# Two group-normalised depthwise convolutions: a few small statistics operations change their engine

**Profiler page.** One profiled execution on the slowest core, in us unless ns is written; L12 is line 12 of the kernel. 1 busy time (PEld: TensorE's weight loads), 2 busy tenths in 40 slices (PEclk: granted clock), 3 DMA queues, 4 the chain that ended last, 5 costly groups with the idle time before them and its releaser, 6 DMA issues.

```text
span 3095.1 us, 76496 instructions
## 1 busy us (share of the span) xinstructions
PE 2856.5 (92%) x28676; PEld 1816.6 (59%) x28676; DVE 2803.7 (91%) x5372; ACT 2160.3 (70%) x3969; POOL 2185.4 (71%) x2322
## 2 busy tenths in 40 slices
PE   4789999999999999999999999999999999999996
PEld 2456666656656566556666666556566565566664
DVE  6769999989999999999999999999999999999985
ACT  4657767767777777677777777777767767777771
POOL 5657767767777767777777777777777776777773
PEclk9889999999999999999999999999999999999998
DMA  8998888878888888888888888888888888888866
GB/s 244 235 236 244 227 233 230 246 210 241 235 234 225 230 231 236 230 237 234 231 225 238 235 229 235 231 226 234 234 234 238 224 232 232 236 226 236 237 176 179
DMA packets 966561, 712.45 MB, mean 230 GB/s; under 512 B 102958, under 2 KB 904750, under 8 KB 966126
## 3 DMA queue, kind: packets, MB, share of 16 engines
q1 hardware_dynamic: 511534, 383.52, 45.7%
q10 hardware_dynamic: 405504, 201.38, 22.3%
q0 software_dynamic: 49152, 122.65, 16.1%
HBM read 259.73 MB, written 220.81 MB: 155 GB/s over the span
## 4 chain that ended last, share of the span: by engine, by line
DVE 30%; POOL 21%; DMA 16%; issue 13%; PE 11%; ACT 5%; ACTq 2%; SPq 1%; DVEq 0%; POOLq 0%
DMA BT<-H 16%; POOL H L654 15%; PE PS L751 6%; DVE H L478 6%; DVE X L495 6%; DVE BT L518 6%; DVE BN L487 5%; PE PS L784 4%; POOL H L676 3%; POOL BT L668 3%; ACT Z L568 3%; ACT H L565 2%; ACTq L579 2%; DVE X L459 1%; DVE TMP L428 1%
## 5 line engine op out<-in xcount | busy, mean ns | idle before, releaser
L751 PE MATMUL PS<-H,BAND 128*128 128x512 f16 x6912 | 1575.8, 387 | 19.3 <-POOL H L676 11.0
L751 PEld LDWEIGHTS PS<-H,BAND 128*128 128x128 f16 x6912 | 1019.2, 150 | 552.7 <-issue 109.5
L784 PE MATMUL PS<-BT,BAND 118*32 118x512 f16 x21504 | 1265.6, 391 | 57.2 <-issue 35.6
L676 POOL TENSOR_TENSOR H<-Z,H 128x512 f16<-128x512 f32 x768 | 841.7, 1097 | 645.6 <-ACT Z L568 644.7
L784 PEld LDWEIGHTS PS<-BT,BAND 118*32 118x32 f16 x21504 | 767.8, 132 | 506.9 <-issue 161.8
L654 POOL TENSOR_SCALAR H<-X,RB 128x512 f16<-128x512 f32 x768 | 890.5, 1171 | 79.5 <-DVE RB L449 67.5
L565 ACT ACTIVATE H<-X,RB 128x512 f16<-128x512 f32 x768 | 619.6, 807 | 464.3 <-DVE H L478 442.0
L518 DVE COPY BT<-BT 39x4256 f16<-39x4256 f16 x384 | 578.9, 1508 | 137.7 <-DMA BT<-H 127.8
L568 ACT ACTIVATE Z<-X,RB 128x512 f32<-128x512 f32 x768 | 616.0, 802 | 0.0
L548 ACT ACTIVATE Z<-X,RB 128x512 f32<-128x512 f32 x768 | 561.5, 803 | 30.6 <-issue 24.1
L495 DVE SCALAR_TENSOR_TENSOR X<-PS,SC,X 128x512 f32<-128x512 f32 x768 | 527.5, 740 | 23.8 <-PE PS L751 23.6
(11 more groups left out here) (49 smaller groups left out, 461.0 us busy)
## 6 DMA issues: line engine op xcount, KB each, us to landing
X<-in_x SPq DMA_DIRECT2D x768, 256.0 KB, 4.6
out_y<-X ACTq DMA_DIRECT2D x768, 256.0 KB, 6.2
BT<-H POOLq DMA_DIRECT2D x384, 162.1 KB, 4.8
BT<-H POOLq DMA_DIRECT2D x384, 149.6 KB, 4.9
BT<-H SPq DMA_DIRECT2D x576, 99.8 KB
BT<-H SPq DMA_DIRECT2D x384, 62.3 KB
BT<-H SPq DMA_DIRECT2D x192, 83.1 KB
rows<-v_all SPq DMA_DIRECT2D x8, 1638.0 KB, 13.2
```

What stands on the lines that cost most here:

```text
L676: g.tensor_tensor(part(H1, n, 1, img, O1, P1), Z[:, img, :].rearrange("p (c w) -> p c w", c=CC), part(H1, n, 0, img, O1, P1), ALU.subtract ...
L751: last = mm(PA[:, ch, :], band[:, j, ws, :], data[:, :, O1 - 1 + j:O1 - 1 + j + W], start=k == 0, stop=k == 3 * K1 - 1)
L784: last = mm(banks2(n)[b * BL:(b + 1) * BL, ch, :], band[:, j, :], rows, start=j == 0, stop=j == K2 - 1, tile_position=(0, b * BL))
```

**Old kernel.**

| what | value |
|---|---|
| time, median of 3 runs | 3099.36 us (3096.78 to 3108.79) |
| the profiled execution: its own time, its span | 3096.89 us, 3095.1 us |
| mean granted TensorE clock | 0.975 |
| TensorE matmul busy | 2856.5 us (92%) |
| VectorE busy | 2803.7 us (91%) |
| ScalarE busy | 2160.3 us (70%) |
| GpSimd busy | 2185.4 us (71%) |
| chain of waits, by engine | VectorE 30%, GpSimd 21%, DMA 16%, issue 13%, TensorE 11%, ScalarE 5% |

**Reference program.**

```python
def _gn(v, G=32, eps=1e-5):
    B_, C_, H_, W_ = v.shape
    g = v.reshape(B_, G, C_ // G, H_, W_)
    m = jnp.mean(g, axis=(2, 3, 4), keepdims=True)
    s = jnp.var(g, axis=(2, 3, 4), keepdims=True)
    return ((g - m) / jnp.sqrt(s + eps)).reshape(v.shape)

x = x + _L0_conv_ref(_gn(x), L0_conv_k)        # 3x3, padding 1, depthwise
x = x + _L1_conv_ref(_gn(x), L1_conv_weight)   # 7x7, padding 3, weight averaged over four rotations
```

**Patch.** VectorE keeps the reduction of conv 2's sums out of PSUM; the operations from there to scale and shift go to GpSimd, which takes the power of -0.5 in place of root, reciprocal and Newton step. The two operations that turn the aggregated statistics of x into mean squares go to GpSimd as well. For conv 1 VectorE keeps the work, with the Newton step written in one operation less. ScalarE takes only conv 1's root.

```diff
+        aggregated = sem("aggregated")
         mq_ready = sem("mq_ready")
+        taken = sem("taken2")
         fin = [sem("fin1"), sem("fin2")]
         summed = [sem("summed1"), sem("summed2")]
-        root = [sem("root1"), sem("root2")]
+        root = sem("root1")
...
-        FIN = 10
+        FIN = (9, 7)
...
-            def take_sums(layer, u):
-
-                f, tmp = fin[layer], TMP[:, layer]
-                mean, msq = ST[:, layer, :, 0], ST[:, layer, :, 1]
-                dve.wait_ge(summed[layer], u + 1)
-                if layer == 0:
-                    v.tensor_copy(ST[:, 0, :, :], PST[:, 0:2 * NI].rearrange("p (i s) -> p i s", s=2)).then_inc(f, 1)
-                else:
-                    v.tensor_reduce(ST[:, 1, :, :], PST.rearrange("p (c i s) -> p i s c", c=CPU_, s=2), AXX,
-                                    ALU.add).then_inc(f, 1)
-                dve.wait_ge(f, u * FIN + 1)
+            def take_sums2(u):
+
+                dve.wait_ge(summed[1], u + 1)
+                if u > 0:
+                    dve.wait_ge(fin[1], u * FIN[1])
+                v.tensor_reduce(ST[:, 1, :, :], PST.rearrange("p (c i s) -> p i s c", c=CPU_, s=2), AXX,
+                                ALU.add).then_inc(taken, 1)
+
+            def statistics1(u):
+
+                f, tmp, rb, at0 = fin[0], TMP[:, 0], RB[:, 0, u % 2], u * FIN[0]
+                mean, msq = ST[:, 0, :, 0], ST[:, 0, :, 1]
+                dve.wait_ge(summed[0], u + 1)
+                v.tensor_copy(ST[:, 0, :, :], PST[:, 0:2 * NI].rearrange("p (i s) -> p i s", s=2)).then_inc(f, 1)
+                dve.wait_ge(f, at0 + 1)
                 v.tensor_tensor(tmp[:, 0], mean, mean, ALU.mult).then_inc(f, 1)
-                dve.wait_ge(f, u * FIN + 2)
+                dve.wait_ge(f, at0 + 2)
                 v.tensor_tensor(tmp[:, 1], msq, tmp[:, 0], ALU.subtract).then_inc(f, 1)
-                dve.wait_ge(f, u * FIN + 3)
+                dve.wait_ge(f, at0 + 3)
                 v.tensor_scalar(tmp[:, 2], tmp[:, 1], 0.0, EPS, ALU.max, ALU.add).then_inc(f, 1)
-
-            def scale_and_shift(layer, u):
-
-                f, tmp, rb = fin[layer], TMP[:, layer], RB[:, layer, u % 2]
-                mean = ST[:, layer, :, 0]
-                dve.wait_ge(root[layer], u + 1)
+                dve.wait_ge(root, u + 1)
                 v.reciprocal(tmp[:, 4], tmp[:, 3]).then_inc(f, 1)
-                dve.wait_ge(f, u * FIN + 5)
-                v.tensor_tensor(tmp[:, 0], tmp[:, 2], tmp[:, 4], ALU.mult).then_inc(f, 1)
-                dve.wait_ge(f, u * FIN + 6)
+                dve.wait_ge(f, at0 + 5)
+                v.scalar_tensor_tensor(tmp[:, 0], tmp[:, 4], -0.5 * ZS, tmp[:, 2], ALU.mult, ALU.mult).then_inc(f, 1)
+                dve.wait_ge(f, at0 + 6)
                 v.tensor_tensor(tmp[:, 1], tmp[:, 0], tmp[:, 4], ALU.mult).then_inc(f, 1)
-                dve.wait_ge(f, u * FIN + 7)
-                v.tensor_scalar(tmp[:, 5], tmp[:, 1], -0.5, 1.5, ALU.mult, ALU.add).then_inc(f, 1)
-                dve.wait_ge(f, u * FIN + 8)
-                v.scalar_tensor_tensor(rb[:, 0], tmp[:, 4], ZS, tmp[:, 5], ALU.mult, ALU.mult).then_inc(f, 1)
-                dve.wait_ge(f, u * FIN + 9)
+                dve.wait_ge(f, at0 + 7)
+                v.scalar_tensor_tensor(rb[:, 0], tmp[:, 1], 1.5 * ZS, tmp[:, 4], ALU.add, ALU.mult).then_inc(f, 1)
+                dve.wait_ge(f, at0 + 8)
                 v.scalar_tensor_tensor(rb[:, 1], mean, -1.0, rb[:, 0], ALU.mult, ALU.mult).then_inc(f, 1)
...
-                    take_sums(1, n // CPU_)
+                    take_sums2(n // CPU_)
...
-                    u = n // CPU_
                     for img in range(NI):
-                        v.bn_aggr(MQ1[:, img, :], BN[:, :, img, :]).then_inc(mq_ready, 1)
-                    dve.wait_ge(mq_ready, u * (NI + 2) + NI)
-                    v.tensor_tensor(MSQ[:], MQ1[:, :, 0], MQ1[:, :, 0], ALU.mult).then_inc(mq_ready, 1)
-                    dve.wait_ge(mq_ready, u * (NI + 2) + NI + 1)
-                    v.tensor_tensor(MQ1[:, :, 1], MQ1[:, :, 1], MSQ[:], ALU.add).then_inc(mq_ready, 1)
-
-                n = t - 3
-                if real(n) and n % CPU_ == 0:
-                    scale_and_shift(1, n // CPU_)
...
-                    take_sums(0, n // CPU_)
-                    scale_and_shift(0, n // CPU_)
+                    statistics1(n // CPU_)
...
-            def take_root(layer, u):
-                act.wait_ge(fin[layer], u * FIN + 4)
-                nc.scalar.activation(TMP[:, layer, 3], TMP[:, layer, 2], ACT.Sqrt).then_inc(root[layer], 1)
+            def take_root1(u):
+                act.wait_ge(fin[0], u * FIN[0] + 4)
+                nc.scalar.activation(TMP[:, 0, 3], TMP[:, 0, 2], ACT.Sqrt).then_inc(root, 1)
...
-                n = t - 3
-                if real(n) and n % CPU_ == 0:
-                    scale_and_shift(1, n // CPU_)
+                        v.bn_aggr(MQ1[:, img, :], BN[:, :, img, :]).then_inc(aggregated, 1)
+
                 n = t - 4
                 if real(n):
                     dve.wait_ge(high_gathered[n % 2], ((at(n) - n % 2) // 2 + 1) * HIGH_LANDED)
@@ -595,14 +586,11 @@
                 n = t - 4
                 if real(n):
                     if n % CPU_ == 0:
-                        act.wait_ge(fin[1], (at(n) // CPU_) * FIN + FIN)
+                        act.wait_ge(fin[1], (at(n) // CPU_) * FIN[1] + FIN[1])
                     normalise2(n, at)
-                n = t - 3
-                if real(n) and n % CPU_ == 0:
-                    take_root(1, at(n) // CPU_)
...
+            g.memset(MHALF[:], -0.5).then_inc(zeroed, 1)
+            pool.wait_ge(zeroed, 15)
+
+            def mean_squares(u):
+
+                pool.wait_ge(aggregated, NI * (u + 1))
+                g.tensor_tensor(MSQ[:], MQ1[:, :, 0], MQ1[:, :, 0], ALU.mult).then_inc(mq_ready, 1)
+                pool.wait_ge(mq_ready, 2 * u + 1)
+                g.tensor_tensor(MQ1[:, :, 1], MQ1[:, :, 1], MSQ[:], ALU.add).then_inc(mq_ready, 1)
+
+            def scale_and_shift2(u):
+
+                f, tmp, rb = fin[1], TMP[:, 1], RB[:, 1, u % 2]
+                mean, msq = ST[:, 1, :, 0], ST[:, 1, :, 1]
+                pool.wait_ge(taken, u + 1)
+                g.tensor_tensor(tmp[:, 0], mean, mean, ALU.mult).then_inc(f, 1)
+                pool.wait_ge(f, u * FIN[1] + 1)
+                g.tensor_tensor(tmp[:, 1], msq, tmp[:, 0], ALU.subtract).then_inc(f, 1)
+                pool.wait_ge(f, u * FIN[1] + 2)
+                g.tensor_scalar(tmp[:, 2], tmp[:, 1], 0.0, EPS, ALU.max, ALU.add).then_inc(f, 1)
+                pool.wait_ge(f, u * FIN[1] + 3)
+                g.tensor_tensor(tmp[:, 3], tmp[:, 2], MHALF[:], ALU.pow).then_inc(f, 1)
+                pool.wait_ge(f, u * FIN[1] + 4)
+                g.tensor_scalar(rb[:, 0], tmp[:, 3], ZS, None, ALU.mult).then_inc(f, 1)
+                g.tensor_scalar(tmp[:, 4], tmp[:, 3], -ZS, None, ALU.mult).then_inc(f, 1)
+                pool.wait_ge(f, u * FIN[1] + 6)
+                g.tensor_tensor(rb[:, 1], mean, tmp[:, 4], ALU.mult).then_inc(f, 1)
...
                     high_parts2(t - 4, at)
                     gather_high(t - 4)
+                if real(t - 3) and (t - 3) % CPU_ == 0:
+                    scale_and_shift2((t - 3) // CPU_)
                 if real(t + 1):
                     low_parts1(t + 1, at)
+                if real(t + 2) and (t + 2) % CPU_ == 0:
+                    mean_squares((t + 2) // CPU_)
...
-                    pe.wait_ge(mq_ready, (at(u) // CPU_ + 1) * (NI + 2))
+                    pe.wait_ge(mq_ready, (at(u) // CPU_ + 1) * 2)
...
-                    pe.wait_ge(fin[1], (at(t - 3) // CPU_) * FIN + 1)
+                    pe.wait_ge(taken, at(t - 3) // CPU_ + 1)
                 if real(t + 1) and (t + 1) % CPU_ == 0:
-                    pe.wait_ge(fin[0], (at(t + 1) // CPU_) * FIN + 1)
+                    pe.wait_ge(fin[0], (at(t + 1) // CPU_) * FIN[0] + 1)
```

More of the change, by code:

```diff
@@ L100, in conv_program @@
         MQ1 = sb("MQ1", [P, NI, 2], F32)
+        MHALF = sb("MHALF", [P, NI], F32)
         MSQ = sb("MSQ", [P, NI], F32)
@@ L597, in slot @@
                     if n % CPU_ == 0:
-                        act.wait_ge(fin[1], (at(n) // CPU_) * FIN + FIN)
+                        act.wait_ge(fin[1], (at(n) // CPU_) * FIN[1] + FIN[1])
                     normalise2(n, at)
-                n = t - 3
-                if real(n) and n % CPU_ == 0:
-                    take_root(1, at(n) // CPU_)
                 n = t + 1
                 if real(n) and n % CPU_ == 0:
-                    act.wait_ge(fin[0], (at(n) // CPU_) * FIN + FIN)
+                    act.wait_ge(fin[0], (at(n) // CPU_) * FIN[0] + FIN[0])
                 for img in range(NI):
@@ L614, in slot @@
                 if real(n) and n % CPU_ == 0:
-                    take_root(0, at(n) // CPU_)
+                    take_root1(at(n) // CPU_)
             walk(act, slot)
@@ L642, in _ @@
```

(5 more changed lines are left out.)

**Estimate beforehand.** TensorE (busy 92% of the span) and VectorE (91%) were taken to bound the kernel nearly together. A quarter of VectorE's 210 us relief counted as gain: 3099 - 52 = 3047 us, 8 times in 10 between 2990 and 3103 us.

**Outcome.** New time over old: 1.0127, so slower.

The changed kernel takes 3140.17 us (median of 4 runs, 3131.26 to 3148.67), the kernel before 3098.07 us over its own 4. The ratio is 1.0127 (95% interval 1.01 to 1.0154): 1.3% slower. The profiled execution took 3148.67 us, its span is 3146.9 us, and its mean granted clock is 0.962 where it was 0.975.

What follows compares the result with a forecast made beforehand.

Steps and rivals of the forecast that it cites:

- The squares still stand ahead of TensorE's matmul, now on GpSimd: Conv 1's statistics matmul: TensorE's 97.7 us wait there, mostly for the mean squares, stays; small GpSimd operations put at 0.3 us each.
- VectorE loses 3.3 us of work a unit, 210 us in all: VectorE, each of 64 units: two mean-square, nine conv 2 and one conv 1 operations go, with small gaps.
- I count a quarter of the 210 us as gain: Whole kernel: VectorE's relief does not all reach the end, as it waits longer for the gather; 52 us gained.
- GpSimd has room: it waits 645.6 us: GpSimd ahead of the low parts: its wait for ScalarE, 10 us a unit, leaves room for about 3.5 us a unit.
- The strongest way to the other side, 3131 us: Slow GpSimd operations, 6 us or more a unit, delay high parts, gather and copy 0.5 us a unit: 32 us more.

**Why the prediction was wrong.**

It said 3047 us (2990 to 3103) and faster; measured were 3140.17 us, 1.3% slower (1.0 to 1.5%).

**The main cause: the mean squares on GpSimd meet VectorE's gather copy, and TensorE waits for them.** With the two squares alone put back on VectorE the kernel took 3097 us (ratio 0.9985, from 1.0127), and with only the squares left on GpSimd it took 3133 us (1.009, where 0.9972 without them): 1.2 to 1.4% of the time both ways. With all of the change kept, and VectorE's copy made to wait for the squares, it took 3107 us, and their duration fell from a median of 1271 ns to 198 ns. From aggregation to squares ready it was 0.70 us (median) on VectorE; on GpSimd it was 2.65 us (median), two copies of 1.28 us and a little more, and both squares were slow in 35 of 64 units. Conv 2's last channel and all that follows on TensorE stand behind the matmul that needs the squares; TensorE's wait there was 107.0 us, and 57.9 us with the squares back; with only the squares left on GpSimd it was 129.8 us, and 90.1 us without them. The Trainium skill, "SBUF — State Buffer", section "🔬 SBUF: two separate sides", says that GpSimd shares a pair of ports with VectorE's operations in a two-port mode or with two inputs in SBUF, as an exclusive lock: whichever starts first has it for the whole instruction, and the other blocks fully. The trace agrees: every slow square ended within 0.07 us of the end of a copy, and four high parts took 5.12 us over two copies and 3.05 us without.

**The clock adds to it.** TensorE's matmuls took longer in the kernels in which it waited more. The same 28676 matmuls were busy for 2877.7 us with all of the change and 2877.9 us with only the squares on GpSimd, at mean granted clocks of 0.962 and 0.963; with the squares on VectorE they were busy for 2861.3 and 2853.8 us, at 0.972 and 0.974. That is 16 of the 50 us between the first pair of profiles and 24 of the 49 us between the second; the rest is idle time of TensorE. In one unit the clock fell during a wait of 4.67 us, and the 28 matmuls behind it took 3.21 us at the lower level, where they took 1.75 us in another unit at the upper. That the waits lower the clock is read from this order; no run holds it steady.

**"The squares still stand ahead of TensorE's matmul, now on GpSimd."** This was the step that failed. The dependence was seen, and the move was taken as neutral. It priced a small operation at 0.3 us from one that took 0.2 us early in the kernel, where no copy runs. The price without a copy beside it was right (0.20 us each, and 0.56 us from aggregation to squares ready when the copy was made to wait); the place was not looked at. In the order of VectorE's program the squares had stood between aggregation and copy, which kept the copy away from them. The change took them out of that order, so VectorE enters the copy just when GpSimd starts the first square.

**"VectorE loses 3.3 us of work a unit, 210 us in all."** Its busy time fell by 157 us. The groups of small operations went from 298.9 us to 120.8 us, 178 us less; the rest of the 210 us was the gaps between them, which are no busy time. Where the 21 us between 178 and 157 us went was not followed. The more important half of that step held: VectorE then waited at the copy (217.6 us, from 137.7).

**"I count a quarter of the 210 us as gain."** No row stood behind the quarter. The relief of conv 2's statistics is real but small, and the same work on GpSimd takes it back. With VectorE relieved and GpSimd given two operations in place of seven the kernel took 3076 us (ratio 0.9924, where 0.9985 with the seven): 0.6% hangs on GpSimd's share. With the seven added to GpSimd and VectorE not relieved it took 3119 us (1.0065, where 0.9972 without): 0.9%, but part of that is VectorE's, whose busy time rose by 63 us, 47 us of it in a multiplication that GpSimd's low parts held up. Moved as the change moves them, they left 0.9985 against 0.9972, no gain. Only conv 1's shorter Newton step was a gain: 3093 us (0.9972, 0.9957 to 0.9988), some 6 us of the 13 us at most that 0.2 us a unit allows.

**"GpSimd has room: it waits 645.6 us."** The waits did take the work: with the seven operations added to GpSimd on a scratch tile it waited 201 us less for ScalarE. But the room lies inside the low parts, between one image and the next, and the new work stands ahead of the first: going from seven operations to two, with VectorE's work unchanged, gave 21 us. With the seven added on the scratch tile the shifted low parts also met a multiplication of VectorE, which took 1.0 us instead of 0.16 in 55 of 64 units, and TensorE's wait for the squares, which VectorE makes, was 118.2 us instead of 90.1. Which of GpSimd's outputs carried the 21 us was not isolated.

**The strongest way to the other side, 3131 us.** Its time came near by chance, as the loss came by another way. It had slow operations on GpSimd delay the next high parts and their gather. The seven operations cost 3.3 us a unit, close to the 2.8 us of that estimate (power 1.1 us against 1), and the loss came from two operations on TensorE's path that VectorE stretched.

**Where the relief went, and what stays open:** with conv 2's statistics taken from VectorE and the squares kept there, TensorE's wait for the squares fell from 90.1 to 57.9 us, but its waits ahead of conv 2's matmuls for which the profile names no releaser rose from 44.3 to 93.3 us (35.6 us in the kernel before, 76.3 us in the changed one). The semaphore records of the trace tell what they were for: in the changed kernel all 26 of TensorE's waits over 0.5 us ahead of these matmuls, and in the kernel with the squares back all 33, ended 0.09 us behind an arrival at the semaphore of the gather of conv 2's low parts. So TensorE came earlier and then stood for that gather. Why the gather did not come earlier too was not followed. Of the clock, no run tells what would be lost if it stayed at the upper level.

**What to carry to other kernels.**

Before a small operation moves to GpSimd, look at what VectorE will run beside it, and above all at what stands next in VectorE's program once the operation is gone; here a 0.2 us operation beside a 1.28 us copy cost 1.27 us, and a dependent pair cost two copies. It goes the other way too: a two-input multiplication of VectorE, 0.16 us alone, took 1.0 us where a low part of GpSimd had just started. If another engine waits for the result, leave it on VectorE, or make the copy wait: one semaphore wait won back 33 of 43 us here. Idle time of GpSimd is room only where it lies, so count the work in front of the operation that others wait for, and look at what the shifted operations will then run beside.

**What the runs showed of the hardware.**

- A GpSimd multiplication or addition on 128x4 float32 takes 0.20 us, or 1.1 to 1.3 us beside VectorE's 39x4256 float16 copy, with nothing between in the 256 squares of two kernels. Its end is then the copy's, 0.06 to 0.07 us later.
- VectorE's 128x4 float32 multiplication of two tiles takes 0.16 us, or 1.0 us when it starts behind the start of GpSimd's 128x512 subtraction (1.1 us), and then ends 0.02 us behind it.
- The power of four elements a partition takes 1.06 to 1.12 us on GpSimd (means of three kernels), five times a multiplication.
- 28 matmuls of 512 columns took 3.21 us at a granted clock of 0.50 and 1.75 us at 1.00.
- Adding a wait to a busy engine made the kernel faster, 3140 to 3107 us, since what it held back was the copy that blocked another engine.
